# Layer 1 self-attention: scores made a second time with keys on partitions, no transposes of probabilities

### What is the reference?

```python
q = (x @ w_Q).reshape(Bs, Ts, H, HD).transpose(0, 2, 1, 3)
k = (x @ w_K).reshape(Bs, Ts, H, HD).transpose(0, 2, 1, 3)
v = (x @ w_V).reshape(Bs, Ts, H, HD).transpose(0, 2, 1, 3)
scores = jnp.einsum('bhtd,bhsd->bhts', q, k) / jnp.sqrt(jnp.asarray(HD, x.dtype))
probs = jax.nn.softmax(scores, axis=-1)
attn = jnp.einsum('bhts,bhsd->bhtd', probs, v)
return attn.transpose(0, 2, 1, 3).reshape(Bs, Ts, H * HD)
```

### Which lines change?

The loop of layer 1's self-attention is a function of its own, `turned_attention`. Scores are first made as before, for their maxima alone. GpSimd splits the negated maxima of a head into three bfloat16 pieces in four small instructions; TensorE turns the pieces into rows by four small matmuls with an identity, and ScalarE copies these rows into three extra partitions of the stacked queries, against which the stacked keys hold ones. A second score matmul then has the keys on partitions and gives scores less their maximum; ScalarE's exponential of it is written where the sums read it. There are no transposes of probabilities and no copies of them. Two PSUM banks hold the first scores, three the second ones, one the rows. The second scores run 8 steps behind the first. The stage ahead clears three partitions of the queries on GpSimd and sets three partitions of the keys to one on VectorE, each over 8192 bfloat16 elements.

```diff
--- before.py
+++ after.py
@@ -1464,11 +1464,12 @@
 
     PIECES = 3, 9
 
-    def __init__(self, core, mem, qT, kT, firsts, early=None):
+    def __init__(self, core, mem, qT, kT, firsts, early=None, base=0):
         core.count += 1
+        self.base = base
         self.nc, self.srcs, layer = core.nc, (qT, kT), core.count
         sides = list(zip(("queries", "keys"), self.srcs))
-        self.stacks = [core.buffer(mem, [PAIRS * D8, H16, a.shape[-1]], n, BF16) for n, a in sides]
+        self.stacks = [core.buffer(mem, [base + PAIRS * D8, H16, a.shape[-1]], n, BF16) for n, a in sides]
         self.parts = [core.buffer(early or mem, [P, 3, a.shape[-1]], "parts", BF16) for _, a in sides]
         self.rest = [core.buffer(early or mem, [P, a.shape[-1]], "rest") for _, a in sides]
         self.spread = [self.nc.dram_tensor(f"{n}_parts_{layer}", (3, D8, H16, a.shape[-1]), BF16, kind="Internal").ap() for n, a in sides]
@@ -1503,7 +1504,7 @@
 
 
         arrived = self.arrived[side, first]
-        rows = self.stacks[side][:, first:last, :].rearrange("c h n -> c (h n)")
+        rows = self.stacks[side][self.base:, first:last, :].rearrange("c h n -> c (h n)")
         part = self.spread[side][:, :, first:last, :].rearrange("i d h n -> i d (h n)")
         for piece in pieces or range(self.PIECES[side]):
             if side:
@@ -1732,6 +1733,150 @@
                                             inverse[:, half, :, :, i:i + 1].broadcast_to([P, TILES, QUAD, D8]), ALU.mult).then_inc(o_ready, 1)
 
 
+SHIFTS = 3
+
+
+def turned_attention(core, q, k, values, o_tok, meanwhile, arrived):
+
+    nc = core.nc
+    n, per_quad, LAG, SR, ER = H16 * TILES, QUAD * TILES, 8, 2, 3
+    ROWS_AT = TILES + 2
+    core_ident = core.const["ident"]
+    with ExitStack() as mem:
+        sb = lambda shape, name, dtype=F32: core.buffer(mem, shape, name, dtype)
+        turned = [sb([P, QUAD, TILES, S], "turned") for _ in range(2)]
+        top, rest = sb([P, 2, TILES], "top"), sb([P, TILES], "rest")
+        pieces, ident = sb([P, 2, SHIFTS, TILES], "pieces", BF16), sb([P, P], "ident", BF16)
+        summed, inverse = sb([P, 2, S], "summed"), sb([P, 2, TILES, QUAD, 2], "inverse")
+        block, ident_ready, scores_ready, max_found, piece_made, rows_ready, rows_copied, turned_ready, probs_ready, values_done, \
+            summed_a, summed_v, back_turned, inverted, o_ready = mem.enter_context(core.stage(
+                "ident_ready", "scores_ready", "max_found", "piece_made", "rows_ready", "rows_copied", "turned_ready", "probs_ready", "values_done",
+                "summed_act", "summed_dve", "back_turned", "sums_inverted", "o_ready"))
+        score = lambda i: core.bank(i % SR)
+        rows_bank = core.bank(SR)
+        score_turned = lambda i: core.bank(SR + 1 + i % ER)
+        sum_bank = lambda quad: core.bank(6 + quad // 2)
+
+        @block.sync
+        def _(sp):
+            meanwhile(sp)
+
+        @block.tensor
+        def _(pe):
+            def scores(i):
+                h, t = i // TILES, i % TILES
+                if i >= SR:
+                    pe.wait_ge(max_found, i - SR + 1)
+                if t == 0:
+                    for there in arrived.get(h, ()):
+                        pe.wait_ge(*there)
+                nc.tensor.matmul(score(i), q[:, h, P * t:P * t + P], k[:, h, :], start=True, stop=True).then_inc(scores_ready, 1)
+
+            def shift_rows(h):
+                pe.wait_ge(piece_made, 4 * h + 4)
+                if h == 0:
+                    pe.wait_ge(ident_ready, 1)
+                else:
+                    pe.wait_ge(rows_copied, h)
+                for t in range(TILES):
+                    mm = nc.tensor.matmul(rows_bank[0:SHIFTS, P * t:P * t + P], pieces[:, h % 2, :, t], ident, start=True, stop=True)
+                mm.then_inc(rows_ready, 1)
+
+            def turned_scores(c):
+                h, t = c // TILES, c % TILES
+                if t == 0:
+                    pe.wait_ge(rows_copied, h + 1)
+                if c >= ER:
+                    pe.wait_ge(probs_ready, c - ER + 1)
+                nc.tensor.matmul(score_turned(c), k[:, h, P * t:P * t + P], q[:, h, :], start=True, stop=True).then_inc(turned_ready, 1)
+
+            def head_values(quad, t):
+                pe.wait_ge(probs_ready, per_quad * (quad + 1))
+                for j in range(QUAD):
+                    mm = nc.tensor.matmul(sum_bank(quad)[SLOT * j:SLOT * j + SLOT], values[:, t, QUAD * quad + j, :], turned[quad % 2][:, j, t, :],
+                                          start=(quad % 2 == 0 and t == 0), stop=(quad % 2 == 1 and t == TILES - 1))
+                mm.then_inc(values_done, 1)
+
+            for i in range(n + LAG):
+                if i < n:
+                    scores(i)
+                if i >= ROWS_AT and (i - ROWS_AT) % TILES == 0 and (i - ROWS_AT) // TILES < H16:
+                    shift_rows((i - ROWS_AT) // TILES)
+                c = i - LAG
+                if c >= 0:
+                    turned_scores(c)
+                    if c >= per_quad and c % per_quad % 4 == 2:
+                        head_values(c // per_quad - 1, c % per_quad // 4)
+            for t in range(TILES):
+                head_values(H16 // QUAD - 1, t)
+            core.fill(SR, 2)
+            for half in range(2):
+                if half:
+                    pe.wait_ge(summed_v, 1)
+                else:
+                    pe.wait_ge(summed_a, 1)
+                for t in range(TILES):
+                    mm = nc.tensor.transpose(core.bank(half)[:, P * t:P * t + P], summed[:, half, P * t:P * t + P], core_ident)
+                mm.then_inc(back_turned, 1)
+            core.fill(SR, 4)
+
+        @block.scalar
+        def _(act):
+            nc.scalar.copy(ident, core_ident).then_inc(ident_ready, 1)
+            for i in range(ROWS_AT, n + LAG):
+                c = i - LAG
+                if c >= 0:
+                    quad = c // per_quad
+                    act.wait_ge(turned_ready, c + 1)
+                    if c % per_quad == 0 and quad >= 2:
+                        act.wait_ge(values_done, TILES * (quad - 1))
+                    nc.scalar.activation(turned[quad % 2][:, c // TILES % QUAD, c % TILES, :], score_turned(c), ACT.Exp).then_inc(probs_ready, 1)
+                if (i - ROWS_AT) % TILES == 0 and (i - ROWS_AT) // TILES < H16:
+                    h = (i - ROWS_AT) // TILES
+                    act.wait_ge(rows_ready, h + 1)
+                    nc.scalar.copy(q[0:SHIFTS, h, :], rows_bank[0:SHIFTS]).then_inc(rows_copied, 1)
+            core.bring_table(ACT.Sqrt)
+            act.wait_ge(values_done, TILES * H16 // QUAD)
+            nc.scalar.copy(summed[:, 0, :], sum_bank(0)).then_inc(summed_a, 1)
+
+        @block.gpsimd
+        def _(pool):
+            for h in range(H16):
+                pool.wait_ge(max_found, TILES * (h + 1))
+                if h >= 2:
+                    pool.wait_ge(rows_ready, h - 1)
+                piece, lowest = pieces[:, h % 2], top[:, h % 2, :]
+                nc.gpsimd.tensor_copy(piece[:, 0, :], lowest).then_inc(piece_made, 1)
+                pool.wait_ge(piece_made, 4 * h + 1)
+                nc.gpsimd.tensor_tensor(rest, lowest, piece[:, 0, :], ALU.subtract).then_inc(piece_made, 1)
+                pool.wait_ge(piece_made, 4 * h + 2)
+                nc.gpsimd.tensor_copy(piece[:, 1, :], rest).then_inc(piece_made, 1)
+                pool.wait_ge(piece_made, 4 * h + 3)
+                nc.gpsimd.tensor_tensor(piece[:, 2, :], rest, piece[:, 1, :], ALU.subtract).then_inc(piece_made, 1)
+            pool.wait_ge(piece_made, 4 * H16)
+
+        @block.vector
+        def _(dve):
+            for i in range(n):
+                h, t = i // TILES, i % TILES
+                dve.wait_ge(scores_ready, i + 1)
+                if t == 0 and h >= 2:
+                    dve.wait_ge(piece_made, 4 * (h - 1))
+                nc.vector.reduce_max(top[:, h % 2, t:t + 1], score(i), AX, negate=True).then_inc(max_found, 1)
+            dve.wait_ge(values_done, TILES * H16 // QUAD)
+            nc.vector.tensor_copy(summed[:, 1, :], sum_bank(2)).then_inc(summed_v, 1)
+
+            to = o_tok.rearrange("p t (b i j d) -> p t b i (j d)", b=2, i=2, d=D8)
+            for half in range(2):
+                dve.wait_ge(back_turned, half + 1)
+                back = core.bank(half).rearrange("p (t j c) -> p t j c", t=TILES, c=SLOT)
+                nc.vector.reciprocal(inverse[:, half], back[:, :, :, 2 * D8:2 * D8 + 2]).then_inc(inverted, 1)
+                dve.wait_ge(inverted, half + 1)
+                for i in range(2):
+                    nc.vector.tensor_tensor(to[:, :, half, i, :].rearrange("p t (j d) -> p t j d", d=D8), back[:, :, :, D8 * i:D8 * i + D8],
+                                            inverse[:, half, :, :, i:i + 1].broadcast_to([P, TILES, QUAD, D8]), ALU.mult).then_inc(o_ready, 1)
+
+
 SELF_KEYS = [(P * i, P) for i in range(4)]
 
 
@@ -1752,12 +1898,12 @@
```

(14 more changed lines are left out.)

### What did one profiled run look like?

How to read it: one execution, slowest core, us unless ns; L and a number is a source line. 1 busy time by engine, 2 the same in 40 slices (tenths; PEclk the granted TensorE clock), 3 DMA queues, 4 the chain that set the end, 5 groups by cost and what they waited for, 6 DMA issues and landing times. The chain is left out here.

```text
span 1324.6 us, 31915 instructions; the slowest of 8 cores (1313.0 to 1324.6 us)
## 1 busy us (share of the span) xinstructions
PE 1157.8 (87%) x12284; PEld 779.5 (59%) x12284; DVE 802.9 (61%) x2074; ACT 740.2 (56%) x1478; POOL 285.7 (22%) x221
## 2 busy tenths in 40 slices
PE   6998889987989789999899999997586889889887
PEld 2795746654547356767667667666353446448473
DVE  3742536657945477877777788773386955345332
ACT  3423432227857367777677777774275868235242
POOL 1230000000000364555555555450000000020000
PEclk9998989988999899999999999999857999889877
DMA  2000065002000235353452634321289206000000
GB/s 64 13 1 1 1 210 150 1 21 75 1 1 1 72 101 164 95 136 117 109 148 75 172 83 130 90 73 34 69 239 265 65 4 194 1 0 1 1 1 3
DMA packets 53379, 98.88 MB, mean 75 GB/s; under 512 B 9827, under 2 KB 27869, under 8 KB 51917
## 3 DMA queue, kind: packets, MB, share of 16 engines
q1 hardware_dynamic: 51773, 95.19, 26.2%
q10 hardware_dynamic: 1456, 1.65, 0.5%
HBM read 73.03 MB, written 23.79 MB: 73 GB/s over the span
## 5 line engine op out<-in xcount | busy, mean ns | idle before, releaser
L1640 PE MATMUL ps<-work,prob 128*128 128x128 f32 (+1 forms) x768 | 122.5, 285 | 27.1 <-ACT prob L1680 18.7
L1640 PEld LDWEIGHTS ps<-work,prob 128*128 128x128 f32 (+1 forms) x768 | 96.0, 149 | 68.6 <-ACT prob L1680 39.0
L226 ACT ACT_TABLE_LOAD x81 | 103.9, 1283 | 31.0 <-PEq L148 29.7
L2398 POOL TENSOR_TENSOR rows<-rows,sined 128x1024 f32<-128x1024 f32 x48 | 113.3, 2361 | 33.5 <-DVE sined L2296 33.5
L2017 PE MATMUL ps<-Wqkv,shifted 128*128 128x512 f32 x192 | 102.9, 641 | 15.8 <-POOL shifted L2408 4.1
L2393 POOL TENSOR_TENSOR rows<-rows,lengths 128x1024 f32<-128x1024 f32 x48 | 91.1, 1901 | 88.7 <-DVE lengths L2268 87.1
L214 PE MATMUL ps<-idle 128*128 128x512 bf16 x352 | 101.0, 419 | 8.1 <-PEq L148 8.1
L1704 DVE TENSOR_REDUCE top<-ps 128x1 f32<-128x512 f32 (+1 forms) x128 | 72.5, 580 | 49.7 <-PE ps L1631 49.5
L1680 ACT ACTIVATE prob<-ps,top 128x154 f32<-128x154 f32 (+1 forms) x192 | 83.0, 495 | 5.0 <-DVE top L1704 4.2
L2188 ACT ACTIVATE square<-ps 128x512 f32<-128x512 f32 x96 | 57.1, 597 | 30.3 <-PE ps L2017 28.4
L1612 ACT COPY turned<-ps 128x512 f32<-128x512 f32 (+1 forms) x104 | 60.1, 580 | 20.2 <-PE ps L1640 19.9
(11 more groups left out here) (556 smaller groups left out, 2545.3 us busy)
## 6 DMA issues: line engine op xcount, KB each, us to landing
by_window<-values_of_tokens SPq DMA_DIRECT2D x48, 512.0 KB
values_of_tokens<-values SPq DMA_DIRECT2D x24, 512.0 KB, 2.7
Wqkv<-in_L_ffn_Wqkv SPq DMA_DIRECT2D x6, 1536.0 KB, 10.6
window<-relative SPq DMA_DIRECT2D x16, 512.0 KB, 8.9
relative<-shared SPq DMA_DIRECT2D x12, 576.0 KB, 9.6
Wo<-in_L_ffn_Wo SPq DMA_DIRECT2D x6, 512.0 KB, 8.0
gate<-in_L_ffn_gate SPq DMA_DIRECT2D x9, 256.0 KB, 7.8
up<-in_L_ffn_up SPq DMA_DIRECT2D x9, 256.0 KB, 8.0
```

Source lines behind the costliest of these rows:

```text
L226: self.nc.scalar.activation(self.spare[:, self.tables - 1:self.tables], self.const["cols"][:, 0:1], func)
L1640: mm = nc.tensor.transpose(turned_at(i)[:, g, k, :], prob[:, i % PR, g, a:a + m], core.const["ident"])
L2398: nc.gpsimd.tensor_tensor(a, a, sined[:, kind, :], ALU.add).then_inc(added, 1)
```

### How fast was the old version?

| | before |
|---|---|
| time, median of 3 runs | 1331.21 us (1326.13 to 1331.98) |
| the profiled execution's own time | 1326.41 us |
| its span on the slowest core (core 5; cores 1313.0 to 1324.6) | 1324.6 us |
| TensorE matmul busy | 1157.8 us (87%) |
| VectorE busy | 802.9 us (61%) |
| ScalarE busy | 740.2 us (56%) |
| GpSimd busy | 285.7 us (22%) |
| attention loop of layer 1: first score matmul to the start of the last sums | 305.13 to 372.55 us |

### Faster or slower?

Run time went up by 1.3%.

The changed kernel is slower. Its executions took 1342.89, 1345.3, 1350.33 and 1402.82 us (median 1347.82) against a median of 1328.68 us before. The ratio is 1.013 with a 95% interval of 1.0079 to 1.0181, so 10 to 24 us more. The profiled execution took 1345.3 us, its slowest core (core 1) 1343.5 us.

What follows compares the result with a forecast made beforehand. It took each head as bound by a serial burst, not a full engine: 3.2 + 5 x 3.0 + 10 x 3.6 + about 6.5 gives 61 us against 67.4; with a start 1 us late, net gain 5.5, so 1325.5 us, range 1317 to 1333.

Steps and rivals of the forecast that it cites:

- every matmul of the loop at the full clock: Attention loop, TensorE: a score holds it 0.22 us, sums 0.91 us, so 2.9 us a head instead of 4.2.
- the delay of the loop's start: Stage ahead of the loop: VectorE setting 8192 key elements at about 0.95 ns each ends its part some 1 us late.
- Three engines were nearly full in the loop: Loop before: TensorE busy 19.13 of 20 us, VectorE 18.03, ScalarE 16.74; the change would leave 2.9, 2.4, 2.9 us a head.
- A head with sums takes 3.7 us: Loop, serial burst after a head's last maximum through GpSimd, rows, second score, sums, next score: 3.7 us, ten heads at 3.6.
- A head without sums takes 3.0 us: Start of the loop: five heads without sums in between take 3.0 us each.
- About 6.5 us from the last maximum to the last sums: End of the loop: about 6.5 us of exponentials before the last sums start.
- The strongest way to the slower side: Loop: GpSimd's chain over 2 us, TensorE waits, a head costs 4.7 us, kernel about 1339 us; slower overall had 0.10.

### Why was the prediction wrong?

The prediction was 1325.5 us, about 5.5 us faster; the kernel became 1.3% slower (1.0079 to 1.0181). The change takes the transposes of probabilities and their copies out of the attention loop and makes the scores twice. Two steps of the prediction failed: it took every matmul of the loop at the full clock, and it put the delay of the loop's start at 1 us. In their place the runs show a loop at half clock, which gave back 9.5 us, and a start 6.2 us late. The stretch that holds this stage, from the first matmul of the query projection to the transposition of the sums, took 100.7 us instead of 88.0, and these 12.7 us divide as follows.

| part | us | shown by |
|---|---|---|
| the loop starts later, behind two memsets | +6.2 | 22.6 against 16.4 us from the projections to the first score |
| the loop's own gain at (nearly) full clock | -6.7 or more | 57.0 against 63.7 us, six cores, with idle matmuls that keep the clock up |
| given back by half clock in the loop | +6.4 or more | 63.4 against those 57.0 us |
| the second scores run eight steps behind | +3.7 | 11.7 against 8.0 us from the last first score to the end, both at full clock |
| half clock in this tail | +3.1 | 14.8 against 11.7 us in the mean of the cores |

**The main cause is that the relieved loop runs at half clock.** Before, TensorE was at 1.2 GHz for 6.8 us of the loop; after, for 30.9 us of it and 7.7 us of the tail, together 9.5 of the 12.7 us, and it cancels nearly the whole gain of the loop. With the memsets replaced by DMAs and the wait ahead of the loop filled, the same loop still ran 29.4 us at half clock and the stretch took 93.2 us; one idle matmul, whose result nobody reads, in each of the loop's first 24 steps brought that to 3.4 us of half clock and 87.0 us in the mean of six of the eight cores, and the whole kernel to a ratio of 1.0004 (0.9949 to 1.006). The second cause is the memsets: with the three extra rows filled by DMA alone the stretch took 92.4 us and the kernel 1.0085 of before (1.0047 to 1.0122). Of these 8.3 us less, 4.2 lie ahead of the loop and 3.1 in the tail, whose clock stayed full. With the full clock alone and the memsets left in, the stretch would take some 91.2 us, an estimate (100.7 less 9.5). So either cause by itself leaves the stretch longer than the 88.0 us of before.

Point by point:

- *Three engines were nearly full in the loop, and the change takes work from all of them.* Right for VectorE and ScalarE: from 18.03 and 16.74 of 20 us to 22.34 and 24.12 of 35. On TensorE a head needs 2.9 us of work instead of 4.2 where the clock is full; where it is half, the eight scores of 0.43 us alone need 3.4 and the sums 1.9, so the engine was still full.
- *A head with sums takes 3.7 us, for the chain maximum, GpSimd's four instructions, rows, second score, sums, next score is serial.* Right within 0.3 us: 3.87 us at full clock on all cores (the prediction's sum went on with 3.6). The four instructions end 1.1 us after the maximum, where 1.3 was forecast. That the chain, and no full engine, sets this pace is read from the trace; with the sums moved two steps away a head took 3.92 us, with a wait for the copy of the rows in place of the old one. What a head would take if VectorE were kept fed is not known.
- *A head without sums takes 3.0 us.* Here the sum failed. It used the matmul times of the loop before, read at full clock. The heads took 3.25, 3.73 and three times 4.09 us, because eight scores at 0.43 us instead of 0.22 fill them, and the first head with sums 6.07 us. That is 19 us for 15, and 41 for 36 in the ten heads behind them (45 on the two cores whose clock stayed low longer). From the first score to the last sums the loop took 71.6 to 71.9 us on six cores (73.9 on two), where 61 were forecast and 67.3 were measured before. With idle matmuls in the first 24 steps a head without sums took 3.26 us and this length was 64.4 us in the mean of six cores: the loop's gain was there, 2.9 us where 6.4 were forecast.
- *The start is about 1 us late, for the time that VectorE takes to set the keys.* This term was mis-sized: 6.2 us. The price of an element was a little high (6.88 us for 8192, 0.84 ns each, against 0.95 taken). What was missed is that GpSimd's clearing of the queries, 6.92 us, stands beside VectorE's copies of the values in the same stage: the first such copy took 5.80 us instead of 0.18, and only behind it came the 6.88 us.
- *About 6.5 us from the last maximum to the last sums.* Right at full clock (6.2 us, before 2.5), 8.2 to 8.4 where the clock fell in the tail. The 3.7 us of the table were thus part of the forecast.
- *The strongest way to the slower side is a chain of over 2 us on GpSimd.* It took 1.1 us. The kernel went to that side by another way, which had no chance of its own in the prediction.

The Trainium skill (TensorE: Matmul & The Clock Gate, What's actually happening) says that a block on the chip watches how busy TensorE has been and passes half of the clock pulses when it has been idle. The trace agrees for the wait of 12.5 us ahead of the loop, in which the granted clock went to 0.50 (core 1, at 301.5 us, with the last idle matmul ended at 298.4). The runs show more: with that wait filled by 84 idle matmuls instead of 28 the clock still fell 2.0 to 4.2 us after the loop's start, while TensorE had one score matmul of 0.22 us for each maximum of 0.6 us and no idle stretch over 0.57. At half clock the records then show it full (26.27 of 27 us). The clock did not return until the float32 sums had begun: within 3 us of the first of them on six cores of the changed kernel, 14 us after it on the other two.

Left open: why the clock stays low with such a full engine, and why the idle matmuls among the scores brought it back. Why the clock fell in the tail on six cores of the changed kernel, and on one core at most in each trace of the variants, is open too. And 3.2 us of the profiled difference lie behind the stretch, in unchanged code (1.1 to 3.8 us in the traces of the five variants without idle matmuls in the loop); they were not explained.

### What carries over to other kernels?

Where a change takes work from a full TensorE, price its matmuls at both clocks and ask which the lighter loop will be granted; compare the granted clock of the stage in both traces before blaming order or waits. A long memset on few partitions costs by its elements per partition (512 elements took VectorE 0.48 us on 3 partitions and 0.485 on 128), and one on GpSimd beside VectorE's copies also holds those: fill such rows by DMA. A lag between two halves of a loop is paid at its end, here 3.7 us for eight steps; no run changed the lag.

### What was not expected of the hardware?

- TensorE's clock fell without a long idle stretch: with 84 idle matmuls ahead of the loop, from full to 0.50 in 2.0 to 4.2 us behind the loop's start, with gaps of 0.57 us at most. With 24 idle matmuls in the loop the time at 0.50 in it fell from 29.4 to 2.6 us in the mean of the cores (two of them ran its first 25 us at 0.81) and the loop from 63.1 to 57.3 us.
- Three VectorE copies of 64 elements took 5.80, 5.72 and 5.65 us beside a GpSimd memset of 6.92 us, and ended with it, on core 1. Each takes 0.18 us alone.
- A memset of 3 partitions and 8192 bfloat16 elements takes 6.88 us on VectorE and 6.92 on GpSimd, 0.84 ns an element. The Trainium skill (VectorE: DVE Perf Modes, Zero memsets can be issued as uint32 (trn2)) says that the time of a memset goes by elements whatever the type. The traces agree: 512 elements took VectorE 485 ns as float32 (before) and 0.48 us as bfloat16 (with the rows filled by DMA).
- Four sums into four different 32-partition parts of one bank hold TensorE for 1.00 us, one alone for 0.98 us. Issued apart they cost four times as much: most heads went from 3.87 to 6.48 us.
